# A graph layer on one core: first-layer products of the nodes kept in a table in the chip's memory

**Profile.** The page is one execution under the profiler, slowest core; times in us unless marked ns, Lnnn a source line. Parts: engine busy times, 40 slices in busy tenths (PEclk is TensorE's granted clock), DMA queues, the critical chain, the costliest instruction groups (busy, mean ns, idle before and its releaser), DMA issues.

```text
span 2170.2 us, 34525 instructions
## 1 busy us (share of the span) xinstructions
PE 1633.8 (75%) x7556; PEld 910.8 (42%) x7556; DVE 1315.9 (61%) x7403; ACT 1184.9 (55%) x2873; POOL 1569.5 (72%) x1607
## 2 busy tenths in 40 slices
PE   5777877767777778677776787787777877777587
PEld 3344444434443344344443444444434444443244
DVE  6666666666656555565565555655655556556745
ACT  4556666556565555555555555555555555555443
POOL 7777777777777777777777777777777777777702
PEclk8988888898889888988889888888888888889789
DMA  5211111121112221222222212222222122222001
GB/s 146 55 49 49 50 48 52 48 52 50 49 50 52 52 50 50 52 52 50 50 50 54 50 50 50 54 50 49 50 54 50 50 51 53 50 50 54 22 17 43
DMA packets 163365, 111.39 MB, mean 51 GB/s; under 512 B 30384, under 2 KB 138196, under 8 KB 163348
## 3 DMA queue, kind: packets, MB, share of 16 engines
q0 software_dynamic: 50048, 51.35, 11.2%
q1 hardware_dynamic: 113156, 59.23, 9.4%
q10 hardware_dynamic: 144, 0.63, 0.1%
HBM read 107.89 MB, written 3.20 MB: 51 GB/s over the span
## 4 chain that ended last, share of the span: by engine, by line
POOL 29%; DVE 29%; DMA 19%; issue 17%; PE 4%; ACT 1%; POOLq 0%; SPq 0%; DVEq 0%; ACTq 0%
POOL raw L376 29%; DMA raw<-in_x_dram,idx 18%; DVE bn L628 8%; DVE bn L618 8%; DVE rows L655 5%; DVE st L642 1%; DVE idx L649 1%; DVE st L240 1%; DVE st L643 1%; DVE onehot L635 1%; PE l L955 1%; PE l L962 1%; DVE st L646 1%; PE l L967 1%; PE tb L978 1%
## 5 line engine op out<-in xcount | busy, mean ns | idle before, releaser
L376 POOL DMA_INDIRECT raw<-in_x_dram,idx x1564 | 1534.7, 981 | 499.9 <-issue 446.6
L618 DVE BATCH_NORM_STATS2 bn<-raw 128x6 f32<-128x64 f32 x1564 | 217.3, 212 | 759.1 <-DMA raw<-in_x_dram,idx 758.2
L859 PE MATMUL l<-h,w 128*128 128x512 f32 x392 | 296.4, 847 | 452.7 <-ACT h L474 451.8
L244 ACT ACTIVATE st<-st,eps 128x18 f32<-128x18 f32 (+2 forms) x211 | 65.1, 308 | 496.1 <-DVE st L240 493.3
L859 PEld LDWEIGHTS l<-h,w 128*128 128x128 f32 x392 | 68.7, 220 | 613.9 <-ACT h L474 612.2
L443 ACT ACTIVATE h<-l,w 128x512 f32<-128x512 f32 x196 | 134.5, 686 | 314.0 <-PE l L859 314.0
L874 PE MATMUL l<-xT,w 128*128 128x512 f32 x392 | 271.5, 782 | 0.0
L885 PE MATMUL agg<-onehot,cen 128*64 128x64 f32 x3128 | 224.5, 225 | 23.5 <-ACT cen L452 22.1
L452 ACT ACTIVATE cen<-t2b,shift,rstd 128x63 f32<-128x63 f32 x780 | 239.8, 422 | 2.7 <-DVE shift L684 2.7
L452 ACT ACTIVATE cen<-t2a,shift,rstd 128x63 f32<-128x63 f32 x784 | 241.1, 422 | 0.0
L885 PEld LDWEIGHTS agg<-onehot,cen 128*64 128x64 f32 x3128 | 197.4, 138 | 61.7 <-ACT cen L452 44.1
(11 more groups left out here) (145 smaller groups left out, 2054.8 us busy)
## 6 DMA issues: line engine op xcount, KB each, us to landing
rows<-in_edge_attr_dram SPq DMA_DIRECT2D x195, 256.0 KB, 2.9
raw<-in_x_dram,idx POOLq DMA_INDIRECT x1564
xn<-in_x_dram SPq DMA_DIRECT2D x6, 512.0 KB
out_dram<-res SPq DMA_DIRECT2D x12, 256.0 KB, 2.1
nat<-in_src_dram SPq DMA_DIRECT2D x1, 768.0 KB
nat<-in_dst_dram SPq DMA_DIRECT2D x1, 768.0 KB
w<-in_weights_dram ACTq DMA_DIRECT2D x1, 614.0 KB, 4.2
rows<-in_edge_attr_dram SPq DMA_DIRECT2D x1, 64.0 KB
```

What stands on the lines that cost most here:

```text
L376: pool.indirect_dma_start(out=raw[:, k, j, :], out_offset=None, in_=x, in_offset=bass.IndirectOffsetOnAxis(ap=idx[:, k, j:j + 1], axis=0)) ...
L618: last = nc.vector.bn_stats(bn[:, RAW_T + q, :], raw[:, j, q, :])
L859: pe.matmul(ps_l2[:, 0:m], wl2[:, :], h1[:, 0:m], start=True, stop=True).then_inc(s_l2, 1)
```

**Timings so far.**

- measured time, median of 3: 2188.02 us (2187.95 to 2189.77)
- span of the profiled execution: 2170.2 us
- busy: PE, DVE, ACT, POOL: 1633.8, 1315.9, 1184.9, 1569.5 us
- chain that ended last: POOL, DVE, DMA, issue: 29%, 29%, 19%, 17%
- DMA, mean over the span: 51 GB/s

**Computes.**

```python
# N=12500 nodes, E=200000 edges (dst sorted), H=64 features, float32
h   = maximum(layernorm(x), 0)
msg = mlp1(concat([h[src], edge_attr]))      # 3 relu layers of 64, layernorm, output layer
agg = segment_sum(msg, dst)
y   = h + mlp2(concat([h, agg, u[0]]))       # the same shape of network, for each node
out = x + y
```

**Patch.** A first phase loads all of `x`, normalises every node (VectorE, with 8 tiles of each of four batches on ScalarE), turns the result, multiplies it by `wl0h` and stores the products in a DRAM tensor, `table`, row by node. The gathers read that table, in four slots instead of two. A gathered tile is the stationary operand of a matmul with the identity, which adds its transpose into the bank where `wl0e` times the edge attributes already stands. The layernorm of the gathered rows, their transposes and the copy of those to SBUF are gone from the loop. A slot is free when the first layer's sums are done (`s_l0`), and VectorE counts staged indices (`s_idx`). The node blocks' part of the loop only copies and turns normalised rows that are there already. `node_in` is cleared by GpSimd instead of VectorE and ScalarE. The output bias is added to the node rows by VectorE in the loop. The tables of indices are turned through three banks instead of seven.

```diff
+    RING = 4
+    BATCHES = [(0, 6), (6, 12), (12, 18), (18, NBLK)]
+    UNITS = [(b, min(b + 2, NBLK)) for b in range(0, NBLK, 2)]
+    table = nc.dram_tensor("first_layer_table", [N, H], f32, kind="Internal").ap()
...
 GpSimd
+            pool.memset(node_in[0:H, :], 0.0)
+            pool.memset(node_in[H:P, NBLK * NODES:AGGW], 0.0).then_inc(s_zeron, 1)
             def gather(k, tiles):
                 for j in range(tiles):
                     pool.indirect_dma_start(
-                        out=raw[:, k, j, :], out_offset=None, in_=x,
+                        out=raw[:, k, j, :], out_offset=None, in_=table,
                         in_offset=bass.IndirectOffsetOnAxis(ap=idx[:, k, j:j + 1], axis=0)).then_inc(s_gath[k], 16)
+            for k in range(YBUF):
+                pool.wait_ge(s_tab[k], tab_stores(k, len(UNITS)))
+            for k in range(RING):
+                pool.wait_ge(s_idx, k + 1)
+                gather(k, TILES)
+            with pool.Fori(1, GROUPS // RING - 1) as v:
+                for k in range(RING):
+                    pool.reg_mov(counts[0], v * RING + (k + 1))
+                    pool.reg_mov(counts[1], v * RING + (k + 1 - RING))
+                    staged, taken = (pool.snap(reg, min_val=1, max_val=GROUPS) for reg in counts)
+                    pool.wait_ge(s_l0, taken)
+                    pool.wait_ge(s_idx, staged)
                     gather(k, TILES)
...
-            for q in range(PAIRS):
-                xq = xn[:, q * TILES:(q + 1) * TILES, :]
-                pool.tensor_tensor(xq, xq, bo_all[:, :].unsqueeze(1).to_broadcast([P, TILES, H]), ALU.add).then_inc(s_xhb, 1)
...
 ScalarE, first phase; in the loop the copy of ps_ta to xT is gone
+            def unit_rows(u):
+                act.wait_ge(s_ut, u + 1)
+                act.activation(xu[u % 2][:, 0:n], ps_ut[u % 2][:, 0:n], ACT.Copy).then_inc(s_utc, 1)
+            def unit_products(u):
+                act.wait_ge(s_uy, u + 1)
+                act.activation(ysb[:, k, 0:n], ps_uy[u % 2][:, 0:n], ACT.Copy).then_inc(s_uyc, 1)
...
 VectorE, first phase
+            def table_stats(m):
+                dve.wait_ge(s_x[m], 16 * (1 + (b1 == NBLK)))
+                for t in range(lo, hi):
+                    last = nc.vector.bn_stats(nbn[:, t, :], xn[:, t, :])
+                link(last)
+                mean_steps(link, nbn[:, lo:hi, :], nst[:, :, lo:hi])
+                var_step(nst[:, :, lo:hi]).then_inc(s_pvar, 1)
+            def table_norm(m):
+                dve.wait_ge(s_proot, m + 1)
+                rstd_steps(link, nst[:, :, lo:hi], nrstd[:, lo:hi])
...
+                link(nc.vector.tensor_tensor(hs[:, mine:hi, :], xn[:, mine:hi, :], ...ALU.subtract))
+                nc.vector.scalar_tensor_tensor(hs[:, mine:hi, :], hs[:, mine:hi, :], 0.0, ...ALU.max, ALU.mult).then_inc(s_pln, 1)
...
 VectorE, loop
-                if gathered is not None:
-                    dve.wait_ge(s_gath[j], gathered)
-                    for q in range(raws):
-                        last = nc.vector.bn_stats(bn[:, RAW_T + q, :], raw[:, j, q, :])
...
-                    nc.vector.tensor_tensor(rows[:, j, 0, 0:raws, :], raw[:, j, 0:raws, :], ...ALU.subtract).then_inc(s_free[j], 1)
-                    nc.vector.scalar_tensor_tensor(rows[:, j, 0, 0:raws, :], ...ALU.max, ALU.mult).then_inc(s_norm, 1)
+                if staged is not None:
+                    dve.wait_ge(s_gath[staged], done)
+                    stage(i + (RING - 1), staged)
...
+                    nc.vector.tensor_tensor(xb, xb, bo_all[:, :].unsqueeze(1).to_broadcast([P, HALF, H]),
+                                            ALU.add).then_inc(s_xbo, 1)
...
+                if agg:
                     dve.wait_ge(s_agg, i - 1)
+                    for c in range(CPG):
+                        add_window(c)
...
 TensorE, first phase
+            def unit_turn(u):
+                    last = pe.transpose(ps_ut[u % 2][:, c * P:(c + 1) * P],
+                                        hs[:, t:t + 2, :].rearrange("p t d -> p (t d)"), ident[:, :])
+            def unit_multiply(u):
+                    last = pe.matmul(ps_uy[u % 2][:, c * P:(c + 1) * P], xu[u % 2][:, c * P:(c + 1) * P], wl0h[:, :],
+                                     start=True, stop=True)
...
 TensorE, loop
+                if opens:
+                    pe.wait_ge(s_h0, i)
+                    pe.wait_ge(s_xb, i + 1)
+                    pe.matmul(ps_l0[:, 0:n], wl0e[:, :], xT[:, 0:n], start=True, stop=False)
...
-                    pe.wait_ge(s_norm, i + 1)
-                        last = pe.transpose(ps_ta[:, c * P:(c + 1) * P],
-                                            rows[:, k, 0, 2 * c:2 * c + 2, :].rearrange("p t d -> p (t d)"), ident[:, :])
...
-                    pe.matmul(ps_l0[:, 0:n], wl0e[:, :], xT[:, GROUP // 2:GROUP // 2 + n], start=True, stop=False)
-                    pe.wait_ge(s_xa, i + 1)
-                    pe.matmul(ps_l0[:, 0:n], wl0h[:, :], xT[:, 0:n], start=False, stop=True).then_inc(s_l0, 1)
+                    pe.wait_ge(s_gath[slot], landed)
+                    for c in range(chunks_in(i)):
+                        last = pe.matmul(ps_l0[:, c * P:(c + 1) * P],
+                                         raw[:, slot, 2 * c:2 * c + 2, :].rearrange("p t d -> p (t d)"), ident[:, :],
+                                         start=False, stop=(c == chunks_in(i) - 1))
+                    last.then_inc(s_l0, 1)
```

More of the change, by code:

```diff
@@ L66, in gnn_layer @@
     TABS = 2 * TABK
+    HALF = 4
+    NODES = HALF * P
+    NBLK = -(-N // NODES)
+    LASTP = (N - (NBLK - 1) * NODES) // HALF
+    assert (N - (NBLK - 1) * NODES) % HALF == 0 and NBLK % 2 == 1
+    PAIRS = -(-NBLK // 2)
+    NBE = 2 * PAIRS
+    AGGW = NBE * NODES + WIN
+    BATCHES = [(0, 6), (6, 12), (12, 18), (18, NBLK)]
+    UNITS = [(b, min(b + 2, NBLK)) for b in range(0, NBLK, 2)]
+    YBUF = 4
+    ACT_SHARE = 8
+    LNT = NBLK * HALF
+    PRO = 8
+    assert (GROUPS - PRO) % 4 == 0 and GROUPS > PRO + 4 * NBLK + 8
+    PAD = -float(1 << 22)
+    SLOW = 64
+    assert E % SLOW == 0
     NATS = sum(1 for n in (E // (P * CHUNK), E % (P * CHUNK) // CHUNK, E % CHUNK) if n)
     WC = 4
-    XSTEP = -(-(NBLK - 1) // 6)
-    XPIECES = [(b, min(b + XSTEP, NBLK - 1)) for b in range(0, NBLK - 1, XSTEP)]
     AT, COLS = weight_columns()
-    ALLT = NPT + 2 * TILES
-    NODE_T, RAW_T, OUT_T = 0, NPT, NPT + TILES
-    ZSPLIT = AGGW * 2 // 5 // 64 * 64
     OUTS = [sum(16 * ((min(2 * q + 2, NBLK) - 2 * q > (2 * q + 2 >= NBLK)) + (2 * q + 2 >= NBLK))
                 for q in range(PAIRS) if q % 2 == k) for k in range(2)]
+    table = nc.dram_tensor("first_layer_table", [N, H], f32, kind="Internal").ap()
     ctx = ExitStack()
@@ L96, in gnn_layer @@
         base_row = sb("base_row", [1, CHUNKS], i32)
[L97 to L100, removed]
+        attr = sb("attr", [P, 2, TILES, H])
+        raw = sb("raw", [P, RING, TILES, H])
+        idx = sb("idx", [P, RING, TILES], i32)
+        ysb = sb("ysb", [P, YBUF, NODES])
+        xT = sb("xT", [P, NODES])
         h0 = sb("h0", [P, NODES])
@@ L154, in gnn_layer @@
         s_w, s_base = sem("s_w"), sem("s_base")
-        s_x = sem("s_x")
+        s_x = [sem(f"s_x{m}") for m in range(len(BATCHES))]
         s_const = sem("s_const")
@@ L158, in gnn_layer @@
         s_natf = sem("s_natf")
-        s_ln = sem("s_ln")
         s_bad = sem("s_bad")
+        s_pvar, s_proot, s_pshift = sem("s_pvar"), sem("s_proot"), sem("s_pshift")
+        s_pln, s_plna = sem("s_pln"), sem("s_plna")
+        s_ut, s_utc, s_uy, s_uyc = sem("s_ut"), sem("s_utc"), sem("s_uy"), sem("s_uyc")
+        s_tab = [sem(f"s_tab{k}") for k in range(YBUF)]
         s_var, s_root = sem("s_var"), sem("s_root")
@@ L221, in chunks_in, with tab_stores, mean_steps @@
             return TAILC if isinstance(g, int) and g == GROUPS - 1 else CPG
[L224 to L232, removed]
+        def tab_stores(k, u):
+            return 16 * sum(1 for v in range(u) if v % YBUF == k)
+        def mean_steps(link, b, s):
             link(nc.vector.tensor_tensor(s[:, 0, :], b[:, :, 1], b[:, :, 4], ALU.subtract))
@@ L286, in _ @@
                              dst.rearrange("(o e) -> o e", o=1)[:, 0:(REALC - 1) * CHUNK + 1:CHUNK]).then_inc(s_base, 16)
+            for u, (b0, b1) in enumerate(UNITS):
+                if u == 4:
+                    for g in range(2):
+                        sp.dma_start(attr[:, g, :, :].rearrange("p (c t) d -> p c (t d)", t=2),
+                                     attr_rows(g * GROUP, CPG, P)).then_inc(s_attr[g], 16)
+                sp.wait_ge(s_uyc, u + 1)
+                y = ysb[:, u % YBUF, :]
+                if b1 < NBLK:
+                    sp.dma_start(node_rows(table, b0, b1), y.rearrange("p (b e) -> p b e", b=2)
+                                 ).then_inc(s_tab[u % YBUF], 16)
+                else:
+                    sp.dma_start(node_tail(table), y[0:LASTP, 0:HALF * H]).then_inc(s_tab[u % YBUF], 16)
```

(149 more changed lines are left out.)

393 lines of the change are left out of this document (162 added, 231 removed).

**Estimate beforehand.** The prediction took GpSimd's gathers to bound the kernel: 60 us to the first gather, 1990 gathering, 20 to the node layers and 89 for them make 2159 us; with 17.8 us outside the span 2177, given as 2176 us, range 2138 to 2220.

**Effect.** The edit saved 1.7% of the run time.

| | before | after |
|---|---|---|
| measured time, median | 2187.98 us (2185.92 to 2189.77) | 2149.07 us (2144.31 to 2155.24) |
| span of the profiled execution | 2170.2 us | 2142.5 us |
| ratio of the times | | 0.9828, 95% interval 0.9808 to 0.9848 |

What follows compares the result with a forecast made beforehand.

Steps and rivals of the forecast that it cites:

- GpSimd's gathers bound it, and slots were not what held them: Gather loop: 1564 gathers, 981 ns mean, set the time; two slots hardly held GpSimd, so four buy little.
- With half of the excess kept, as some stretching by VectorE's other work will stay, 1990 us: First to last gather: 1955 us at 1.25 us each, plus half the excess of the 2032.5 us span before.
- The forecast's rival: Before and in the loop: first gather at 75 us, loop keeps 2032 us, 2234 us; slower by over 0.2% had 0.33.
- First gather at 60 us: Before the loop: loading, normalising, multiplying and storing all nodes delay the first gather from 5.48 to 60 us.
- Bias additions gone, 20 us from the last gather to the node network: After the last gather: without GpSimd's 15.87 us of additions and without normalising rows, 43 us become 20 us.
- The 17.8 us by which the measured time exceeds it: Outside the profiled span: 17.8 us added to the 2159 us span to give the measured time.
- Node network 89 us: End of the kernel: the node layers, 89 us to the end of the 2170.2 us span, stay.

**Why the prediction was right in its direction and much too small in its size.**

The prediction was 2176 us (2138 to 2220); measured were 2149.07 us. That lies in the range, but the time fell by 39 us where 12 us were forecast. **The main cause of the 39 us: of GpSimd's gathers, which bound the kernel before and after, fewer were held by a VectorE instruction (50 us), and 13 stops between them were gone (23 us); that saved 73 us, while waiting for the table cost 62 us and the end of the run gave back 34 us** (against a typical execution of before, whose span is 2187.4 us; 73 + 34 less 62 is 45 us, and the profiled execution after is 5 us below its median). Point by point:

- **GpSimd's gathers bound it, and slots were not what held them: right.** With two slots instead of four the changed kernel took 2151.7 us against 2149.1 us.
- **"With half of the excess kept, as some stretching by VectorE's other work will stay, 1990 us" is the step that failed.** At 1.25 us each the gathers would take 1955 us; the profiled execution before had 77 us more, and the prediction kept 35 of them by a guess, without asking what made them. The stretch took 1976.0 us, 21 us above 1955, against 2048.6 us in a typical execution of before: 72.6 us less, where the step had 42.5 us (2032.5 to 1990). Of the 30 us that it missed, 14 us are the guess, and 16 us come from the profiled execution, whose 2032.5 us were fewer than the typical ones. The forecast's rival, a first gather at 75 us with the stretch unchanged, 2234 us, fell on the stretch. The saving has two causes.
- **First, 50 us: gathers that were held by the one-hot comparison.** A gather that started while VectorE compared `iota` with `dst_tab` (0.68 us, both inputs in SBUF) took 1.1 to 1.6 us instead of 0.94 us. With that comparison left out of the kernel before, and statistics of about the same length with one input in SBUF in its place, the gathers' busy time fell from 1549.7 to 1510.1 us and the time by 38.7 us. The changed kernel still has the comparison. But before, VectorE's turn of the loop began when a group had landed (758 us of its idle time ended so), and so kept a fixed distance to the gathers; for 171 of 196 groups the comparison started 0.2 to 0.6 us ahead of one. Since the change VectorE waits for TensorE's products instead, and the comparison drifts over the gathers, with 5 to 23 of its starts in each tenth of a microsecond of their period: 58 gathers were over 1.1 us instead of 184. Of the 184, 177 started under the comparison, with 69 us of excess; of the 58, 55 with 21 us. That the new wait is what ended the fixed distance is read from the two traces; no run put the wait back alone. Here are the two situations, first before (timeline, VectorE's rows), then after (VectorE and GpSimd):

```profile
1004.55 0.67 DVE L635 TENSOR_TENSOR onehot<-iota,dst_tab 128x512 f32<-128x512 f32 x1
...
1005.76 0.69 DVE L655 TENSOR_TENSOR rows<-raw,st 128x512 f32<-128x512 f32 x1
```

```profile
279.96 0.69 DVE L633 TENSOR_TENSOR onehot<-iota,dst_tab 128x512 f32<-128x512 f32 x1 [0.70 <-issue]
280.11 1.36 POOL L350 DMA_INDIRECT raw<-first_layer_table,idx  x1 [0.30 <-issue]
...
1006.66 0.95 POOL L350 DMA_INDIRECT raw<-first_layer_table,idx  x1 [0.30 <-issue]
1007.19 0.69 DVE L633 TENSOR_TENSOR onehot<-iota,dst_tab 128x512 f32<-128x512 f32 x1 [0.70 <-issue]
1007.91 0.94 POOL L350 DMA_INDIRECT raw<-first_layer_table,idx  x1 [0.30 <-issue]
```

  Before, the gather that started at 1005.07 us, under the comparison, took 1.18 us. After, the one at 280.11 us was caught and took 1.36 us, but at 1007 us the comparison lay between two starts and neither gather was touched. The Trainium skill, page "SBUF — State Buffer", section "Who interferes with whom", says that an instruction of VectorE with both inputs in SBUF contends with GpSimd's reads, and adds, as inferred, that this does not hold back the making of descriptors; here the first half agrees with the trace, and the indirect gathers were held all the same.

- **Second, 22.6 us: stops of about 2 us at every 112th gather, 13 in all, with no releaser in the profile.** They are 26.5 us long, 22.6 us more than the usual 0.30 us before a gather. They hid in the 446.6 us of issue, and the prediction did not look at single gaps. They go by how many semaphores the gathers count. The change has four, as it has four slots, and none of the stops; the changed kernel with two slots and four semaphores took 2151.7 us, and with two semaphores as well 2179.2 us (measured once), with all 13 stops back. So the four slots did pay, by something other than their storage. Why the count of semaphores matters was not found, and four semaphores in the kernel before were not tried.
- **First gather at 60 us: it came at 67.0 us.** The batches go hand to hand more than I had allowed for, as ScalarE takes a batch's square roots only after the copies of the batch before. The timeline after, rows of VectorE and ScalarE:

```profile
34.38 0.19 DVE L225 SCALAR_TENSOR_TENSOR nst<-nst 128x28 f32<-128x28 f32 x1
...
48.05 0.31 ACT L228 ACTIVATE nst<-nst,eps 128x28 f32<-128x28 f32 x1
48.39 0.33 DVE L231 RECIPROCAL nst<-nst 128x28 f32<-128x28 f32 x1 [6.01 <-ACT nst L228]
```

  The last batch's variances were there at 34.6 us, and their roots at 48.4 us; VectorE stood for 6.01 us of that time. The last products were stored from 61.96 us on, and GpSimd's wait for them ended 5 us later. How the 7 us divide among these steps is open, since the 60 us had no terms of their own.

- **Bias additions gone, 20 us from the last gather to the node network: right; it took 16.1 us (43.2 us before).** Moving the additions to VectorE alone brought the kernel before to 2172.3 us, by 16.8 us, since GpSimd's additions had kept a VectorE instruction of 0.18 us waiting for 16.44 us. The same section of the Trainium skill calls the shared port pair an exclusive lock, which the engine that issues first has for the whole instruction. The trace agrees on the blocking, not on the order and the length: VectorE's instruction had started 0.53 us before the first addition, and it ended 0.04 us after the last of 13, which started every 1.22 us and took 1.25 to 1.27 us each, so that nothing lay between them. The other 10 us go with the shorter way of the last groups, without statistics and transposes of gathered rows; no run took that alone.
- **"The 17.8 us by which the measured time exceeds it" was mis-sized: 1.8 us.** I took it for a fixed cost outside the span. It was the difference between one execution and the others: 15 us of it are the busy time of its gathers, 1534.7 us against 1549.7 us. In 13 later executions of the kernel before the span lay 2.2 to 2.3 us below the measured time.
- **Node network 89 us, said to stay: 83.4 us.** The network itself hardly changed: from its start to the end of the last computing instruction it took 80.0 us before and 78.9 us after, at a granted clock of 0.95 of full speed in both. The rest is behind it, in the drain with which GpSimd ends its program (first line before, second after; its length three times in nanoseconds, then its start in microseconds):

```profile
L80 POOLq DRAIN  x1: 10201/10201/10201, 2159.8 to 2159.8; - x1
L72 POOLq DRAIN  x1: 3677/3677/3677, 2136.7 to 2136.7; - x1
```

  It took 10.2 us in all five kernels with two semaphores for the gathers and 3.7 us in all three with four. The changed kernel with two slots has 3.68 us with four semaphores and 10.21 us with two, so this too goes by the semaphores. Before, the kernel ended with this drain; after, it had ended at 2140.4 us and the last store was waited for, which is 4.7 us less behind the network. Why the drain's length goes with the semaphores was not found.

In terms of the sum: 60 + 1990 + 20 + 89 + 18 was 2177; it was 67 + 1976 + 16 + 83 + 2, which is 2144 us, the profiled execution.

**What to carry to other kernels.**

When one engine's chain of equal instructions sets the time, look at the single ones and not at the mean: sort them by length and by gap, and ask of each outlier what ran on the other engines when it started. Here some 80 us of the profiled execution (60 us in long gathers, 21.5 us in stops) lay in outliers that the page showed only as a mean of 981 ns and as issue. Work that is taken off an engine that is not the bottleneck can still pay or cost through its timing, for it changes what the bounding engine meets; and a one-off phase in front of a bound chain costs its full length, here 61.5 us, so what can be had without it (here the bias additions moved, 16.8 us, and perhaps more semaphores and a comparison kept off the gathers' starts, which were not tried on the kernel before) is the cheaper thing to try first.

**What the runs showed of the hardware.**

- A gather by indirect DMA from GpSimd took 0.94 us, with 0.30 us to the next. One that started under a VectorE instruction with two SBUF inputs of 0.69 us was held for up to 0.7 us; 175 that started under statistics with one input in SBUF were not held (0.94 to 0.95 us). By where the comparison started against the gather's start, in the trace after, the mean excess was:

```
comparison starts   0.6-0.5   0.5-0.4   0.4-0.3   0.3-0.2   0.2-0.1   0.1-0 us before the gather   in the 0.8 us after its start
gathers                  13         6         8        13        23        22                             75
mean excess            0.02      0.09      0.23      0.30      0.42      0.25 us                       0.00 us
```

- With two semaphores for the gathers GpSimd stopped for 1.9 to 2.8 us at every 112th gather, in five kernels; with four it never did, in three. Loop length, slots and source did not change it. GpSimd's closing drain took 10.2 us in the same five and 3.7 us in the same three.
- GpSimd's additions with both inputs in SBUF (13 of them, 15.87 us) kept a VectorE instruction that takes 0.18 us otherwise waiting to their end, 16.44 us.
